# Six graph passes over sorted edges: the gathers of two tile places that no edge can fill are left out

### Which function is being tuned?

```python
h = relu(layernorm(x)); x = x + L0(h)   # agg = segment_sum(edge_weight * h[src], dst)
h = relu(layernorm(x)); x = x + L1(h)   # attention, 4 heads: q[src] . k[dst], values v[src]
h = relu(layernorm(x)); x = x + L2(h)   # two GATv2 layers, 4 heads and 1 head
h = relu(layernorm(x)); x = x + L3(h)   # two typed layers, 8 heads, 8 relations
# every attention:
m     = segment_max(score, dst)
ex    = exp(score - m[dst])
alpha = ex / segment_sum(ex, dst)[dst]
out   = segment_sum(value[src] * alpha, dst)
```

### What does the change do?

The gathers of tile places 830 and 831, the last two of the last group, are not started, in all six passes. For the last group's last quarter the readers wait for 32 instead of 64, and the count that each pass adds to that semaphore (from which the waits of later passes are computed) is smaller by 32. All other work on these two tile places stays as it was; it reads what the buffer still holds.

```diff
+LACK = NT - NT_MAX
...
+def rows_wanted(s, j, q):
+
+    return 64 * (q + 1) - (16 * LACK if s == NG - 1 and j == J - 1 else 0)
+
+
+def rows_signals(sem, name, buffers):
+
+    def in_pass(v, j):
+        return 64 * len(range(v, NG, buffers)) - (16 * LACK if (NG - 1) % buffers == v and j == J - 1 else 0)
+    return [[Signal(sem(f"{name}_{v}{j}"), in_pass(v, j)) for j in range(J)] for v in range(buffers)]
...
-        rows_here = [[Signal(sem(f"rows_here_{u}{j}"), 64 * ((NG + 1 - u) // 2)) for j in range(J)] for u in range(2)]
-        rows3_here = [[Signal(sem(f"rows3_here_{w}{j}"), 64 * ((NG + 2 - w) // 3)) for j in range(J)] for w in range(3)]
-        rows4_here = [[Signal(sem(f"rows4_here_{w}{j}"), 64 * ((NG + 3 - w) // 4)) for j in range(J)] for w in range(4)]
+        rows_here = rows_signals(sem, "rows_here", 2)
+        rows3_here = rows_signals(sem, "rows3_here", 3)
+        rows4_here = rows_signals(sem, "rows4_here", 4)
...
-            for t in range(GT):
+            for t in range(min(GT, NT_MAX - s * GT)):
...
-                    e.rows_here[u][j].wait(act, 0, 64 * (q + 1))
+                    e.rows_here[u][j].wait(act, 0, rows_wanted(s, j, q))
...
-                here[v][j].wait(dve, here_no, 64 * (qv + 1))
+                here[v][j].wait(dve, here_no, rows_wanted(s, j, qv))
...
-                    here[v][j].wait(pe, here_no, 64 * (qv + 1))
+                    here[v][j].wait(pe, here_no, rows_wanted(s, j, qv))
```

### What does the profiler show before the change?

How to read it: one execution, slowest core, us unless ns; L and a number is a source line. 1 busy time by engine, 2 the same in 40 slices (tenths; PEclk the granted TensorE clock), 3 DMA queues, 4 the chain that set the end, 5 groups by cost and what they waited for, 6 DMA issues and landing times. The chain is left out here.

```text
span 7063.2 us, 92210 instructions
## 1 busy us (share of the span) xinstructions
PE 4905.6 (69%) x26319; PEld 4070.8 (58%) x26319; DVE 5007.0 (71%) x14623; ACT 1757.9 (25%) x5241; POOL 4834.6 (68%) x5008
## 2 busy tenths in 40 slices
PE   2555555677666677777688888876888886676766
PEld 2444443566655455555466666656777775666665
DVE  4444433777776688888588878856877774788886
ACT  2333332222222122222122222221222221121121
POOL 3777776777775777777477666627777772777774
PEclk7666676777777888888788888877888886777776
DMA  4544445666665444444454454536766774666665
GB/s 135 170 152 163 160 153 159 206 215 211 209 214 147 149 156 154 152 159 160 106 165 161 153 163 156 170 105 223 245 228 227 238 230 120 222 217 221 226 223 139
DMA packets 408009, 1264.30 MB, mean 179 GB/s; under 512 B 128774, under 2 KB 189958, under 8 KB 321110
## 3 DMA queue, kind: packets, MB, share of 16 engines
q1 hardware_dynamic: 200000, 760.63, 30.1%
q0 software_dynamic: 200240, 492.90, 24.7%
q10 hardware_dynamic: 7270, 4.88, 0.2%
HBM read 1081.15 MB, written 176.88 MB: 178 GB/s over the span
## 5 line engine op out<-in xcount | busy, mean ns | idle before, releaser
L755 POOL DMA_INDIRECT gathered_rows<-table_l,arena x3056 | 2981.2, 976 | 1230.3 <-issue 906.8
L1313 PE MATMUL ps<-weighted_rows,onehot 128*128 128x136 f32 (+2 forms) x8320 | 1547.6, 342 | 646.0 <-DVE acc L1165 641.3
L1313 PEld LDWEIGHTS ps<-weighted_rows,onehot 128*128 128x128 f32 x8320 | 1360.0, 241 | 818.3 <-DVE weighted_rows L1154 382.7
L1280 PEld LDWEIGHTS ps<-dst_side,onehot_t 128*128 128x128 f32 x8320 | 1312.3, 234 | 384.1 <-issue 327.0
L755 POOL DMA_INDIRECT gathered_rows<-table_l,src_rel_edges x1120 | 1067.8, 953 | 601.3 <-issue 329.0
L1280 PE MATMUL ps<-dst_side,onehot_t 128*128 x8320 | 1390.1, 322 | 84.6 <-issue 43.3
L1165 DVE TENSOR_TENSOR acc<-acc,ps 128x136 f32 (+2 forms) x4160 | 1186.4, 285 | 121.3 <-PE ps L1313 39.5
L1277 PE MATMUL ps<-gathered_rows,ident 128*128 128x512 f32 x832 | 556.3, 756 | 266.1 <-DMA gathered_rows<-table_l,arena 256.9
L1087 DVE TENSOR_REDUCE scores<-products 128x16 f32<-128x512 f32 (+2 forms) x1040 | 709.0, 682 | 13.3
L878 PE MATMUL ps<-gathered_rows,onehot 128*128 128x128 f32 x1664 | 346.7, 374 | 471.6 <-ACT gathered_rows L815 470.5
L755 POOL DMA_INDIRECT arena<-table_l,src_rel_edges x544 | 517.6, 952 | 178.3 <-issue 159.8
(11 more groups left out here) (314 smaller groups left out, 6233.5 us busy)
## 6 DMA issues: line engine op xcount, KB each, us to landing
onehot_t<-onehots_turned SPq DMA_DIRECT2D x260, 1024.0 KB
onehot<-onehots SPq DMA_DIRECT2D x260, 1024.0 KB, 5.4
onehots<-onehot SPq DMA_DIRECT2D x52, 1024.0 KB, 6.8
onehots_turned<-onehot_t SPq DMA_DIRECT2D x52, 1024.0 KB, 4.3
table_l<-arena SPq DMA_DIRECT2D x50, 1024.0 KB
gathered_rows<-table_l,arena POOLq DMA_INDIRECT x3056, 2.5
segment_flags_sb<-segment_flags SPq DMA_DIRECT2D x1300, 8.2 KB
arena<-type_mask_rows SPq DMA_DIRECT2D x75, 256.0 KB
```

The source lines that it names most:

```text
L755: pool.indirect_dma_start(out=home(v, t // GC)[:, t % GC, :], out_offset=None, in_=table, in_offset=bass.IndirectOffsetOnAxis(ap=index[:, ...
L1280: ins = nc.tensor.matmul(ps[:, BZ + k, g * P:(g + 1) * P], e.ohT[:, u, t * P:(t + 1) * P], kRows[:, bass.ds(bs[t % 8], D)], start=not gat, ...
L1313: ins = nc.tensor.matmul(ps[:, BP + n % 3, at:at + PW], e.oh[:, u, t, :], exvT[:, t, :], start=True, stop=True)
```

### How fast was the old version?

| | |
|---|---|
| median of 3 runs | 7057.05 us (7042.58 to 7068.73) |
| span of the profiled execution | 7063.2 us |
| VectorE (DVE) busy | 5007.0 us (71%) |
| TensorE (PE) busy | 4905.6 us (69%) |
| GpSimd (POOL) busy | 4834.6 us (68%) |
| ScalarE (ACT) busy | 1757.9 us (25%) |
| gathers (L755) | 4992, mean 953 to 976 ns of GpSimd each |
| mean granted TensorE clock | 0.787 |

### What happened to the run time?

About level: a run takes 0.18% less time than it did.

| | median | lowest to highest |
|---|---|---|
| before | 7059.86 us (20 runs) | 7042.58 to 7068.73 |
| after | 7044.68 us (20 runs) | 7038.03 to 7059.04 |

Ratio 0.9982, 95% interval 0.9975 to 0.9988: 12.7 us less (8.5 to 17.6). The profiled execution took 7053.1 us at a mean granted clock of 0.781.

A forecast was written before the change was run, and what follows sets the result against it. The prediction took GpSimd's pace, a gather about every 1.26 us, as the bound. Two fewer save 2.5 us a pass, 15 us at most over six; four to five borders counted give about 11: 7057 - 11 = 7046 us, range 7026 to 7064.

The forecast's parts named there:

- no change beyond 0.5%: Whole kernel: time stays within 0.5%, chance 0.93; faster by over 0.5% has 0.04, slower 0.03.
- The gathers go at 1.26 us each and their pace sets the passes: GpSimd starts a gather about every 1.26 us; a pass of 832 takes at least 1045 us of about 1100 to 1170.
- Four to five of six borders in full, because VectorE holds a backlog where it is busiest: Pass ends: VectorE, busy 976 of 1240 us from 3400 to 4640 us, may hold a backlog; about 11 us gained.
- Two gathers fewer move the landing by 2 x 1.26 = 2.5 us: End of each pass: last gather's landing comes 2.5 us earlier; six passes give 15 us at most.
- The landing takes 5.16 us, and 6.3 us of issue behind it may eat up some of the gain: Last pass's end: last gather lands 5.16 us after its start; 6.3 us of issue follow, so less gain is likely.
- The smaller counts cost nothing: Semaphore counts: the smaller ones are constants of the program, add no instruction and cost nothing.
- The runs scatter by more than the effect: Timed runs: those of before alone spread over 26 us, twice the effect, so scatter mostly sets the range.

### Why was the prediction right, and which of its steps was not?

The prediction was 7046 us, 11 us less; measured were 7044.7 us and 12.7 us less (8.5 to 17.6). The forecast of no change beyond 0.5% held.

The main cause of the measured outcome: four of the six passes (1, 2, 3 and 6) go at the pace of the gathers, and their end waits for the rows of the last one. Left out in these four passes alone, the last eight gathers gave 40 us (30 to 52); left out in passes 4 and 5 alone, 7 us (1 to 13), where GpSimd had waited 113 and 36 us for buffers and the pass kept its length (1308.4 for 1310.3 us in pass 4). The last rows come late because the transfers run behind: the last thirteen places hold no edge and fetch one and the same table row 128 times each. In pass 6 their packets moved at 1.76 us a gather where GpSimd starts one every 1.25 us, and the last packet started 11.0 us after the last gather. With different rows for these places, all gathers kept, the kernel took 22 us less (13 to 30), its last readers starting 3.5 us after the last gather instead of 11.4 in pass 6. Leaving out two such gathers takes them off GpSimd and off this queue. At 1.76 us a gather the last landing comes 3.5 us earlier, 14 us over the four passes: an estimate from pass 6, beside the measured 12.7 us. The last reader of pass 6 came 1056.7 us after the pass's first gather in the profile of before, 1052.1 us in another profile in which this pass is unchanged, and 1048.9 us after the change.

Step by step:

- *The gathers go at 1.26 us each and their pace sets the passes*: right for four passes up to their last group. Eight gathers left out in the middle of them gave 37 us, 1.17 us each (0.84 to 1.50). The passes were put at 1100 to 1170 us; they took 1086.7 to 1310.3, and the two longest, 4 and 5, are those that the pace does not set.
- *Four to five of six borders in full, because VectorE holds a backlog where it is busiest*: about right. (A backlog is work that it has not yet caught up with.) Passes 4 and 5 are the two without the gain. In pass 4 the last rows were read 19.5 us after the last gather whether their last packet started 10.5 or 2.1 us after it. That the readers were held up by VectorE in particular was not tried. Pass 3 is less sure than passes 1, 2 and 6: eight gathers fewer at its end gave only 2.4 us, eight in its middle 12.6, and what two give there is below its own scatter of 7 us.
- *Two gathers fewer move the landing by 2 x 1.26 = 2.5 us*: this term stopped at GpSimd's share and left out that of the transfers. Over four borders the measured 12.7 us are 3.2 us each (2.1 to 4.4), which does not exclude 2.5. So the total came out near by either mechanism, and that is no evidence for this step. At the end of a pass the landing counts, more than GpSimd's time. With the last eight gathers gone and GpSimd kept busy almost as long (it ended 1052.2 us into pass 1 for 1053.4), the kernel still took 35 us less (25 to 47). With six of the last eight replaced by clears of the same length and the last gather kept, it took 25 us less (16 to 34), and that last gather was read 3.7 us after its start.
- *The landing takes 5.16 us, and 6.3 us of issue behind it may eat up some of the gain*: wrong. The product behind it started 11.4 us after the gather, 0.4 us after the last packet; the 6.29 us in front of it were a wait for the same rows, with no releaser that the profile could name. They were 0.56 us after the change and 1.99 us with different rows in the empty places.
- *The smaller counts cost nothing*: nothing in the runs speaks against it, but they were not tried alone.
- *The runs scatter by more than the effect*: right. Before spread over 26 us in 20 runs, and pass 5 alone, untouched in four of the six kernels that were tried, took between 1187.7 and 1207.4 us in their profiles. It took 20 runs of each to put an interval of 9 us on the difference.

The Trainium skill, on the page "DMA: Bandwidth & Descriptors", section "Two DMAs through the same engine are not ordered", says that descriptors in one queue of a DMA engine start in order. The runs agree: in passes 1, 2 and 6 the last gather, itself unchanged, was read after 3.7 us once six slow ones ahead of it were gone, and after 9.6 to 11.4 us with them. The Trainium skill, on the same page, section "Anatomy of one DMA — SWDGE (gpsimd) path", gives about 2.0 us of fixed cost to a DMA issued from GpSimd. With different rows in the empty places, and so without the queue, the reader started 1.8 to 3.3 us after GpSimd's 0.95 us instruction in passes 1, 2 and 6, which is near it.

What stays open: why one row fetched 128 times is slower than 128 different ones, why the end of pass 5 was slow even with different rows, and where the 7 us came from that were timed with eight gathers fewer in passes 4 and 5. The change on top of different rows was not tried; by the pace it would be worth about 10 us (4 x 2.5), an estimate from the traces.

### What carries over to other kernels?

Where an engine that issues transfers never waits, its pace sets the stage only up to the last one; the end is set by when the last rows are read, so measure from the last issue to its reader and compare that with a reader in the middle of the stage. Fill empty places of an index list with different rows, not with one: here that was worth 22 us (13 to 30), and leaving out two gathers in every pass 12.7 us (8.5 to 17.6); the intervals overlap. Idle time marked "issue" ahead of an instruction that reads fetched data can be a wait for that data, as the 6.29 us were here: look at when the last packet of its transfer started before taking it for something else.

### What did the runs show of the hardware?

A gather of 128 rows cost GpSimd 0.95 us and 0.30 us to the next, whether its 128 rows were one or different, but its transfer took about 1.1 us more of the 16 DMA engines' time when all 128 were the same row (83 us over 78 gathers, with packets and bytes the same). Thirteen of them in a row put the last packet 9.2 to 11.0 us behind the last gather's start in passes 1, 2, 3 and 6, where it was 2.1 to 3.8 us with different rows. A second pair of profiles points the same way: with eight gathers left out in the middle of four passes, all thirteen empty places still fetched, the gathers' queue held 24.6% of 7006.6 us, and with the last eight left out in the same four passes 23.9% of 7026.1 us, with 198960 packets each:

```profile
q0 software_dynamic: 198960, 489.76, 24.6%
```

```profile
q0 software_dynamic: 198960, 489.76, 23.9%
```

That is 44 us (give or take 7) more for 32 gathers that fetch one row than for 32 that fetch different ones, 1.4 us each (1.2 to 1.6), somewhat more than in the first pair.
